# LSTM recurrence on two groups of segments: VectorE's order in the exact steps

## The chip, the cores and the metric

The kernel runs on the 8 cores of one Trainium2 chip, the same program on each, with no exchange between them. Each core belongs to one of two batch rows and writes one quarter of its 1024 tokens. The time is the device time of the slowest core, in microseconds, as the median of several runs.

## The reference

One layer chain on x (2 x 1024 x 256): an LSTM, a Mamba block, a hyperbolic attention block with adaLN, and a gated feed-forward network with ternary weights. The change touches only the LSTM:

```python
def step(carry, xw_t):
    prev_h, prev_c = carry
    a = xw_t + prev_h @ Wh          # Wh: 256 x 1024
    i = sigmoid(a[:, :H]); f = sigmoid(a[:, H:2*H])
    o = sigmoid(a[:, 2*H:3*H]); g = tanh(a[:, 3*H:])
    next_c = f * prev_c + i * g
    next_h = o * tanh(next_c)
    return (next_h, next_c), next_h
```

It is a strict recurrence over 1024 tokens. What comes behind it needs all of its h.

## The kernel before

**Stages.** A core first computes x times Wx for all tokens (`lstm_inputs`), then runs the recurrence (`lstm`), then a small block that compares the ends of segments, then Mamba, attention and the feed-forward network. The stages are separate blocks: the next one begins when every engine has left the one before.

**The recurrence in parallel.** The 1024 tokens are cut into 64 segments of 16 tokens, and all segments step together, each one starting 40 tokens early (`WARM`) from zero so that its state has converged when its own tokens begin. That is 56 steps. The 64 segments are two groups of 32 (`g` is 0 or 1). `halves` lists the half-steps in order: step 0 of group 0, step 0 of group 1, step 1 of group 0, and so on, 112 in all. Steps in which the first segments have nothing before them work on fewer columns (29 to 31 segments of a group in place of 32).

**Cheap and exact steps.** In the first 20 steps (`cheap`) h goes to TensorE as one float16 number, and only the high half of the weights is used. In the 36 exact steps, 72 half-steps, h is two float16 numbers, a high and a low part, and both halves of the weights are used. The products with the high and with the low part stand side by side in PSUM, so VectorE has to add them (`sums`, line 435) before ScalarE can take the gates. In the cheap steps `sums` does nothing.

**One exact half-step, engine by engine.** Every engine has its own instruction queue, worked off in order; semaphores tie them together.

- TensorE adds the parts of x times Wx (line 351) into the banks `ps_ifg` and `ps_o` of the group, waits for `X["h"]`, the low part of h (line 451), and then multiplies: 24 matmuls for i, f and g, 8 for o (line 370). In 12 of the half-steps it also computes columns for a later stage (line 484, `ps_ada`).
- VectorE sums i, f, g (`pre<-ps_ifg`, line 435) and o (`pre<-ps_o`, line 435), forms the two products of the cell (line 467, waits for the gates), and the new cell (line 472, waits for the products). Its `high` (line 443) writes the high part of h and waits for ScalarE's tanh of the cell (`tc`, line 405). Its `lower` (line 451) writes the low part and waits for GpSimd's float32 h (`hf`) and for the high part.
- ScalarE takes tanh of i, f, g (line 390, `gates`) and of o (line 395, `og`), copies the previous half-step's h into the history (line 493, last 16 steps), scales o (line 403, `og1`, shown as og<-og), and takes the tanh of the cell (line 405).
- GpSimd multiplies o and the tanh in float32 (line 421, `hf`).

**The order around the change.** It is written out by hand in the VectorE loop over `halves`. In the iteration of half-step n, `high` and `lower` belong to half-step n - 1, that is, to the other group.

Of the kernel before, what the change touches and what calls it, by code (L numbers as in the profile page):

```python
# [276 lines left out]
def lstm(nc, sems, A, xw, rest, low, wq, gate_scale, ident_s, hist, a_neg, differs, adaT):  # L277
# [9 lines left out]
    with ExitStack() as stack:  # L287
# [35 lines left out]
        def columns(j, g):  # L323

            shift = max(0, -(j // LEN))
            lo, hi = max(g * GS, shift), (g + 1) * GS
            return slice(lo, hi), slice(lo - g * GS, GS), j + shift * LEN, slice(lo - shift, hi - shift)

        def run(block, first, again):
# [4 lines left out]
            def both(i):  # L334

                return i >= cheap - 1
# [39 lines left out]
            def _(act):  # L376
# [8 lines left out]
                for n, (i, j, g) in enumerate(halves):  # L385
                    u, X, (seg, own) = i % 2, S[g], columns(j, g)[0:2]
                    source = {n: pre[:, KD * q0:KD * (q0 + q), seg] if i >= cheap else ps[g][n][:, 0, :, own] for n, q0, q in BANKS}
                    ready = {n: (X["pre_" + n], i + 1 - cheap) if i >= cheap else (X["sums_" + n], i + 1) for n, _, _ in BANKS}
                    act.wait_ge(*ready["ifg"])
                    nc.scalar.activation(gates[:, u, 0:3, :, seg], source["ifg"].rearrange("p (q k) s -> p q k s", k=KD),  # L390
                                         ACT.Tanh, scale=unscale).then_inc(X["ifg_gate"], 1)
                    act.wait_ge(*ready["o"])
                    if i:
                        act.wait_ge(X["og1"], i)
                    nc.scalar.activation(og[:, :, seg], source["o"], ACT.Tanh, scale=unscale).then_inc(X["o_gate"], 1)
                    if n:
                        keep(act, *halves[n - 1], not again)
                    act.wait_ge(X["o_gate"], i + 1)
                    if i:
                        act.wait_ge(X["h16"], i)  # L400
                        if both(i - 1):
                            act.wait_ge(X["hf"], i - max(cheap - 1, 0))
                    nc.scalar.activation(og1[:, :, seg], og[:, :, seg], ACT.Copy, scale=HALF, bias=HALF).then_inc(X["og1"], 1)
                    act.wait_ge(X["cell"], i + 1)
                    nc.scalar.activation(tc[:, :, seg], gates[:, 1 - u, 3, :, seg], ACT.Tanh, scale=0.5).then_inc(X["tc"], 1)  # L405
# [17 lines left out]
            @block.vector  # L423
            def _(dve):
                V = nc.vector

                def sums(i, j, g, n):

                    if i >= cheap:
                        X, (seg, own) = S[g], columns(j, g)[0:2]  # L430
                        _, q0, q = next(bank for bank in BANKS if bank[0] == n)
                        dve.wait_ge(X["sums_" + n], i + 1)
                        if i > cheap:
                            dve.wait_ge(X[n + "_gate"], i)
                        V.tensor_reduce(pre[:, KD * q0:KD * (q0 + q), seg], ps[g][n][:, :, :, own].rearrange("p h q s -> p q s h"),  # L435
                                        AX.X, ALU.add).then_inc(X["pre_" + n], 1)

                def high(i, j, g):

                    X, seg = S[g], columns(j, g)[0]  # L440
                    dve.wait_ge(X["og1"], i + 1)
                    dve.wait_ge(X["tc"], i + 1)
                    V.tensor_tensor(h16[:, 1 - i % 2, :, 0, seg], og1[:, :, seg], tc[:, :, seg], ALU.mult).then_inc(X["h16"], 1)  # L443

                def lower(i, j, g):

                    if both(i):
                        u, X, seg = i % 2, S[g], columns(j, g)[0]
                        dve.wait_ge(X["h16"], i + 1)
                        dve.wait_ge(X["hf"], i + 1 - max(cheap - 1, 0))  # L450
                        V.tensor_tensor(h16[:, 1 - u, :, 1, seg], hf[:, :, seg], h16[:, 1 - u, :, 0, seg], ALU.subtract).then_inc(X["h"], 1)  # L451

                if again:
                    shift_ends(dve)
                else:
                    for buffer in (gates[:, :, 3, :, :], h16[:, :, :, :, :]):
                        V.memset(buffer, 0.0).then_inc(init, 1)
                    dve.wait_ge(init, 2)
                for n, (i, j, g) in enumerate(halves):
                    u, X, seg = i % 2, S[g], columns(j, g)[0]  # L460
                    sums(i, j, g, "ifg")
                    if n:
                        high(*halves[n - 1])
                        lower(*halves[n - 1])
                    sums(i, j, g, "o")
                    dve.wait_ge(X["ifg_gate"], i + 1)
                    V.scalar_tensor_tensor(prod[:, :, :, seg], gates[:, u, 0:2, :, seg], 1.0, gates[:, u, 2:4, :, seg],  # L467
                                           ALU.add, ALU.mult).then_inc(X["prods"], 1)
                    dve.wait_ge(X["prods"], i + 1)
                    if j == 0 and not again:  # L470
                        dve.wait_ge(X["kept"], 2)
                    V.scalar_tensor_tensor(gates[:, 1 - u, 3, :, seg], prod[:, 1, :, seg], 0.5, prod[:, 0, :, seg],  # L472
                                           ALU.mult, ALU.add).then_inc(X["cell"], 1)
                high(*halves[-1])
                lower(*halves[-1])
                for X in S:
                    dve.wait_ge(X["h"], LEN - first - max(cheap - 1, 0))
# [20 lines left out]
        def shift_ends(dve):  # L498

            V = nc.vector  # L500
            V.tensor_copy(start_c[:, :, 1:], gates[:, 0, 3, :, 0:SEG - 1]).then_inc(shifted, 1)
            V.tensor_copy(start16[:, :, :, 1:], h16[:, 0, :, :, 0:SEG - 1]).then_inc(shifted, 1)
            V.memset(start_c[:, :, 0:1], 0.0).then_inc(shifted, 1)
            V.memset(start16[:, :, :, 0:1], 0.0).then_inc(shifted, 1)
            dve.wait_ge(shifted, 4)
            V.tensor_copy(gates[:, 0, 3, :, :], start_c[:, :, :]).then_inc(shifted, 1)
            V.tensor_copy(h16[:, 0, :, :, :], start16[:, :, :, :]).then_inc(shifted, 1)
            dve.wait_ge(shifted, 6)
# [1680 lines left out]
```

## Time and profile before

| what | value |
|---|---|
| median of 3 runs | 847.56 us (847.05 to 847.66) |
| profiled execution | 846.56 us, span 844.8 us on the slowest core |
| spans of the 8 cores | 841.9 to 844.8 us |
| busy: TensorE / VectorE / ScalarE / GpSimd | 597.3 / 649.9 / 384.9 / 335.0 us |
| VectorE idle before the sum of i, f, g | 22.5 us, ended by TensorE |

Busy time is that of an engine's own instructions. The recurrence is a part of the span that has to be read by itself: the shares of the whole span mix stages with different limits. The chain of waits of the page reaches back only over the last stages and doesn't come to the recurrence.

### The profile page before, as it was taken

What the parts mean: (1) busy time and instruction counts of PE and PEld (TensorE: products, weight loads), DVE (VectorE), ACT (ScalarE), POOL (GpSimd) and SP (SyncE); (2) the same over time, 40 slices, a digit from 0 to 9 for tenths busy, and PEclk for the clock granted to TensorE, in tenths of its full rate; (3) what the DMA queues carried; (4) which work ended last, traced back from release to release, by engine and by line L of the source; (5) the groups of instructions that cost most, each with busy time, mean ns of one, the idle gap of its engine ahead of it and who ended that gap; (6) DMA issues with size and microseconds to landing.
All of it is one profiled execution on the core that took longest, in us unless ns stands there. A gap on an engine that the chain in (4) does not pass through costs nothing. (4 is left out here: it accounts for less than half of the span.)

```text
span 844.8 us, 15169 instructions; the slowest of 8 cores (841.9 to 844.8 us)
## 1 busy us (share of the span) xinstructions
PE 597.3 (71%) x5444; PEld 364.6 (43%) x5444; DVE 649.9 (77%) x1149; ACT 384.9 (46%) x962; POOL 335.0 (40%) x303
## 2 busy tenths in 40 slices
PE   5958779877749867777638877677565695091998
PEld 2546678766623323222213433232433332071887
DVE  3956687888828999999999999999667476714733
ACT  2357655555535644257423333340243694523531
POOL 1630011111100468776755888876434400000332
PEclk9958999999969989877868889987867596585999
DMA  8120000000000000000000000000229800000000
GB/s 227 56 76 3 3 4 3 4 2 3 3 5 1 0 0 0 0 1 0 0 0 1 0 0 1 0 0 2 76 64 314 283 2 0 0 1 3 2 1 14
DMA packets 12917, 24.42 MB, mean 29 GB/s; under 512 B 3232, under 2 KB 7840, under 8 KB 12832
## 3 DMA queue, kind: packets, MB, share of 16 engines
q1 hardware_dynamic: 12832, 23.34, 8.6%
q8 instruction: 47, 0.77, 0.4%
q14 instruction: 38, 0.31, 0.1%
HBM read 23.07 MB, written 0.26 MB: 28 GB/s over the span
## 5 line engine op out<-in xcount | busy, mean ns | idle before, releaser
L980 POOL TENSOR_TENSOR hc<-hh,cb 128x512 f32<-128x512 f32 x126 | 226.6, 1820 | 123.3 <-DVE hh L1110 108.7
L851 PE MATMUL ps_y<-hc,ident 128*128 128x512 f32 x256 | 158.5, 736 | 17.3 <-POOL hc L980 17.0
L958 ACT ACTIVATE ab<-dt,a_neg 128x512 f32<-128x512 f32 x128 | 90.0, 718 | 99.5 <-DVE hh L1110 99.5
L1110 DVE TENSOR_TENSOR_SCAN hh<-ab,state,bx 128x512 f32<-128x512 f32 x64 | 106.1, 1703 | 0.2 <-POOL hc L980 0.2
L1110 DVE TENSOR_TENSOR_SCAN hh<-ab,bx 128x512 f32<-128x512 f32 x64 | 102.5, 1637 | 0.1
L851 PEld LDWEIGHTS ps_y<-hc,ident 128*128 128x128 f32 x256 | 56.7, 231 | 91.2 <-POOL hc L980 46.7
L421 POOL TENSOR_TENSOR hf<-og,tc 128x62 f32<-128x62 f32 (+2 forms) x74 | 23.7, 321 | 160.7 <-ACT tc L405 98.6
L370 PE MATMUL ps_ifg<-h,wq 128*128 128x64 f16 (+2 forms) x1728 | 62.7, 193 | 27.6 <-DVE h L451 27.5
L1083 DVE TENSOR_TENSOR bx<-uu,ps_b 128x2048 f32<-128x2048 f32 x32 | 72.3, 2259 | 0.1
L370 PEld LDWEIGHTS ps_ifg<-h,wq 128*128 128x128 f16 x1728 | 54.2, 98 | 36.1 <-DVE h L451 34.7
L764 PE MATMUL ps_b<-bc_parts,sel 128*128 128x512 bf16 x32 | 14.7, 459 | 65.1 <-DVE bx L1083 65.1
L435 DVE TENSOR_REDUCE pre<-ps_ifg 128x186 f32<-128x372 f32 (+2 forms) x72 | 39.8, 553 | 22.5 <-PE ps_ifg L370 22.5
L390 ACT ACTIVATE gates<-pre 128x186 f32<-128x186 f32 (+2 forms) x72 | 26.0, 361 | 43.6 <-DVE pre L435 43.6
L1946 PE MATMUL ps_gh<-g_in_bf,g_h 128*128 128x256 bf16 x384 | 42.1, 273 | 0.0
L764 PEld LDWEIGHTS ps_b<-bc_parts,sel 128*128 128x128 bf16 x32 | 3.3, 102 | 89.7 <-issue 89.7
L1997 POOL TENSOR_TENSOR g_rest<-g_full,g_in_bf 128x256 f32<-128x256 f32 x24 | 19.6, 820 | 51.9 <-ACT g_in_bf L1976 23.5
L1946 PEld LDWEIGHTS ps_gh<-g_in_bf,g_h 128*128 128x128 bf16 x384 | 37.6, 98 | 4.3
L203 PE MATMUL ps_in<-xT,wx 128*128 128x512 f32 x64 | 31.8, 643 | 8.6 <-DMA wx<-in_Wx 8.6
L443 DVE TENSOR_TENSOR h<-og,tc 128x60 f16<-128x60 f32 (+3 forms) x112 | 24.4, 218 | 15.6 <-ACT tc L405 15.6
L351 PE MATMUL ps_ifg<-xw,ident_s 128*128 128x180 bf16 (+3 forms) x112 | 29.3, 262 | 9.0 <-PEq L155 9.0
L467 DVE SCALAR_TENSOR_TENSOR prod<-gates 128x120 f32<-128x120 f32 (+3 forms) x112 | 31.5, 281 | 1.6 <-ACT gates L390 1.6
L405 ACT ACTIVATE tc<-gates 128x60 f32<-128x60 f32 (+3 forms) x112 | 28.6, 255 | 9.0 <-DVE gates L472 9.0
(354 smaller groups left out, 1312.9 us busy)
## 6 DMA issues: line engine op xcount, KB each, us to landing
g_h<-in_h1T SPq DMA_DIRECT2D x1, 4096.0 KB, 28.6
g_h<-in_h2T SPq DMA_DIRECT2D x1, 4096.0 KB, 37.6
w_f<-in_w_f SPq DMA_DIRECT2D x2, 1024.0 KB, 8.4
w_ada<-in_w_ada SPq DMA_DIRECT2D x1, 1536.0 KB, 7.3
xT<-in_xT SPq DMA_DIRECT2D x2, 512.0 KB, 8.8
wx<-in_Wx SPq DMA_DIRECT2D x2, 512.0 KB, 9.3
wh<-in_Wh SPq DMA_DIRECT2D x1, 1024.0 KB, 10.6
w_in<-in_w_in SPq DMA_DIRECT2D x1, 1024.0 KB, 7.6
```

The costliest lines, as they stand in the source:

```text
L203: last = nc.tensor.matmul(ps[:, i % RING, :], wx[:, k, g * P:(g + 1) * P], xT[:, k, tb * BANK:(tb + 1) * BANK], start=k == 0, stop=k == KD ...
L351: nc.tensor.matmul(ps[g][n][:, 0, :, own], ident_s[:, :], part[:, token, KD * q0:KD * (q0 + width), at], start=m == 0, stop=False, skip_gr ...
L370: last = nc.tensor.matmul(ps[g][n][:, :, q, own], wq[:, w, k, col:col + P], h16[:, u, k, :, seg], start=False, stop=k == KD - 1 and w == 1 ...
L405: nc.scalar.activation(tc[:, :, seg], gates[:, 1 - u, 3, :, seg], ACT.Tanh, scale=0.5).then_inc(X["tc"], 1)
L435: V.tensor_reduce(pre[:, KD * q0:KD * (q0 + q), seg], ps[g][n][:, :, :, own].rearrange("p h q s -> p q s h"), AX.X, ALU.add).then_inc(X["p ...
L467: V.scalar_tensor_tensor(prod[:, :, :, seg], gates[:, u, 0:2, :, seg], 1.0, gates[:, u, 2:4, :, seg], ALU.add, ALU.mult).then_inc(X["prods ...
L851: nc.tensor.matmul(ps_y[:, c, :], ident[:, :], hc[:, c, :], start=False, stop=n == DS - 1, skip_group_check=True).then_inc(S["y"], 1)
L958: nc.scalar.activation(ab[:, r % 2, c, :], dt[:, j, c, :], ACT.Exp, scale=a_neg[:, c, n:n + 1]).then_inc(S["ab"], 1)
L980: nc.gpsimd.tensor_tensor(hc[:, c, :], hh[:, r % 2, c, :], cb[:, r % 3, :], ALU.mult).then_inc(S["hc"], 1)
L1083: nc.vector.tensor_tensor(bx[:, r % 2, :, :], uu[:, j, :, :], ps_b[:, :].unsqueeze(1).broadcast_to([P, CI, L]), ALU.mult).then_inc(S["bx"], 1)
L1110: nc.vector.tensor_tensor_scan(hh[:, r % 2, c, :], ab[:, r % 2, c, :], bx[:, r % 2, c, :], state[:, n, c:c + 1] if j else 0.0, ALU.mult, A ...
L1946: last = nc.tensor.matmul(ps_h[:, (layer * FC + c) % 3, 0:OWN], weight(w)[:, k, c * P:(c + 1) * P], chunk(layer * FC + k)[:, p, :], start= ...
```

## The change

```diff
                 for n, (i, j, g) in enumerate(halves):
                     u, X, seg = i % 2, S[g], columns(j, g)[0]
-                    sums(i, j, g, "ifg")
                     if n:
                         high(*halves[n - 1])
                         lower(*halves[n - 1])
+                    sums(i, j, g, "ifg")
                     sums(i, j, g, "o")
                     dve.wait_ge(X["ifg_gate"], i + 1)
```

In each half-step VectorE's sum of i, f and g now comes after the high and low parts of the half-step before, directly ahead of the sum of o. Before, it came ahead of them. The instructions and what they wait for are the same.

## Rows read from the trace of the kernel before

**Rows 1.** Busy time by stretches: us, engines' busy time (instructions), granted clock, DMA share, GB/s.
```profile
78.00:84.00 6.00, 5.43 (x112) 4.48 (x109) 3.77 (x18) 4.74 (x23) 0.00 (x0) 0.52 0.02 4
96.00:236.00 140.00, 109.81 (x2778) 101.25 (x2778) 111.25 (x437) 76.85 (x325) 23.40 (x73) 1.00 0.01 3
```

**Rows 2.** Waits from 96 to 235 us: who, for whom, total us, times, longest.
```profile
DVE pre L435 <- PE ps_ifg L370: 22.5, 72, 0.5
PE ps_ifg L370 <- DVE h L451: 27.5, 60, 0.7
```

**Rows 3.** Timeline, one exact half-step: start, duration, engine, line, operation, idle before.
```profile
155.96 0.56 DVE L435 TENSOR_REDUCE pre<-ps_ifg 128x192 f32<-128x384 f32 x1 [0.32 <-PE ps_ifg L370]
...
156.07 0.32 POOL L421 TENSOR_TENSOR hf<-og,tc 128x62 f32<-128x62 f32 x1 [1.57 <-ACT og L403]
...
156.44 0.21 DVE L443 TENSOR_TENSOR h<-og,tc 128x62 f16<-128x62 f32 x1
...
156.68 0.22 DVE L451 TENSOR_TENSOR h<-hf,h 128x62 f16<-128x62 f32 x1
156.82 0.28 DVE L435 TENSOR_REDUCE pre<-ps_o 128x64 f32<-128x128 f32 x1
...
156.96 0.87 PE L370 MATMUL ps_ifg<-h,wq 128*128 128x62 f16 x24 [0.46 <-DVE h L451]
...
157.88 0.55 DVE L435 TENSOR_REDUCE pre<-ps_ifg 128x186 f32<-128x372 f32 x1 [0.31 <-PE ps_ifg L370]
```

**Rows 4.** Timeline, the last half-step of the recurrence.
```profile
232.67 0.56 DVE L435 TENSOR_REDUCE pre<-ps_ifg 128x192 f32<-128x384 f32 x1 [0.31 <-PE ps_ifg L370]
...
233.26 0.36 ACT L390 ACTIVATE gates<-pre 128x192 f32<-128x192 f32 x1 [0.61 <-DVE pre L435]
...
233.74 0.28 DVE L467 SCALAR_TENSOR_TENSOR prod<-gates 128x128 f32<-128x128 f32 x1
...
234.06 0.22 DVE L472 SCALAR_TENSOR_TENSOR gates<-prod 128x64 f32<-128x64 f32 x1
...
234.31 0.26 ACT L405 ACTIVATE tc<-gates 128x64 f32<-128x64 f32 x1
234.67 0.23 DVE L443 TENSOR_TENSOR h<-og,tc 128x64 f16<-128x64 f32 x1 [0.39 <-ACT tc L405]
234.70 0.37 POOL L421 TENSOR_TENSOR hf<-og,tc 128x64 f32<-128x64 f32 x1 [1.60 <-ACT tc L405]
...
235.18 0.23 DVE L451 TENSOR_TENSOR h<-hf,h 128x64 f16<-128x64 f32 x1 [0.28 <-POOL hf L421]
```

**Rows 5.** Timeline, the first gates of the recurrence.
```profile
53.01 0.32 ACT L390 ACTIVATE gates<-ps_ifg 128x174 f32<-128x174 f32 x1
...
53.44 0.28 DVE L467 SCALAR_TENSOR_TENSOR prod<-gates 128x116 f32<-128x116 f32 x1 [1.62 <-ACT gates L390]
```

**Rows 6.** Timeline, from the last cheap step into the exact ones.
```profile
95.00 0.25 ACT L405 ACTIVATE tc<-gates 128x60 f32<-128x60 f32 x1 [0.21 <-DVE gates L472]
...
95.40 0.35 POOL L421 TENSOR_TENSOR hf<-og,tc 128x60 f32<-128x60 f32 x1 [44.74 <-ACT tc L405]
...
95.85 0.22 DVE L451 TENSOR_TENSOR h<-hf,h 128x60 f16<-128x60 f32 x1 [0.28 <-POOL hf L421]
...
96.57 0.26 ACT L405 ACTIVATE tc<-gates 128x64 f32<-128x64 f32 x1 [0.69 <-DVE gates L472]
```

**Rows 7.** Line 435: duration in ns (min/median/max), first and last start, forms.
```profile
L435 DVE TENSOR_REDUCE pre<-ps_ifg x72: 531/556/558, 97.0 to 232.7; 128x192 f32<-128x384 f32 x52, 128x186 f32<-128x372 f32 x16, 128x180 f32<-128x360 f32 x4
```

**Rows 8.** Timeline, TensorE in a cheap step at the lower clock.
```profile
59.52 0.36 PE L351 MATMUL ps_ifg<-rest,ident_s 128*128 128x192 bf16 x1
...
59.68 0.25 PE L351 MATMUL ps_o<-xw,ident_s 128*128 128x64 bf16 x1
```

**Rows 9.** Groups of instructions from 96 to 236 us: count, busy us, mean ns, idle before.
```profile
L484 PE MATMUL ps_ada<-cond,w_ada 128*128 128x1 f32 x48 | 7.0, 250 | 0.0
```

## The prediction

> **What bounds the kernel now.** I read the table by stretches first, then who waited for whom inside the recurrence, then single half-steps in order of time. The table [rows 1] puts the exact steps into 96 to 236 us: a half-step is one group of one step, there are 72 of them (the count of VectorE's wait in [rows 2]), so a half-step takes about 1.91 us. TensorE is busy most of that stretch at its upper level of 2.4 GHz (granted 1.00), but it isn't simply full: it waits 27.5 us for line 451, the low part of h, and VectorE waits 22.5 us for TensorE's i, f and g sums, 0.31 us in each of the 72 half-steps [rows 2]. Two engines that wait for each other mean a loop. The reader is to find it in [rows 3], one half-step of group A in the first six rows (B is the other group):
>
> - 155.96: VectorE starts A's sum of i, f, g (0.56 us). 156.44: the high part of B's h, 0.48 later. 156.68: B's low part, 0.24 later.
> - 156.96: TensorE starts B's products, 0.28 after the low part began. 157.88: VectorE starts B's sum of i, f, g, 0.92 later.
>
> 0.48 + 0.24 + 0.28 + 0.92 = 1.92 us, the whole period. So one period now is: sum, high, low, TensorE, next sum. What is not in it is just as important. GpSimd's full-precision h of B is written from 156.07 to 156.39 [rows 3], under A's sum of i, f, g; so the cell, its tanh, and GpSimd are hidden behind TensorE and that sum. VectorE can start the sum because it is placed ahead of the high part, which would have to wait for the tanh.
>
> **The change part by part.** No instruction is added or removed, and no DMA is moved. For the cheap steps the sum of i, f, g is an empty call, so 40 half-steps of the first stage and everything before it keep their order. In the 72 exact half-steps VectorE's order becomes: high(B), low(B), sum ifg(A), sum o(A), products(A), cell(A), then high(A), low(A), sum ifg(B), and so on.
>
> What it frees: the low part no longer stands behind a 0.48 us sum. GpSimd's result is there at 156.39 and the low part starts at 156.68 [rows 3], so TensorE could at best start some 0.2 to 0.3 us earlier relative to GpSimd. What it adds: VectorE's queue is in order, and the instruction that follows the cell of A is now the high part of A, which waits for the tanh of that same cell, and then the low part of A, which waits for GpSimd. Queued behind these two are B's sums, on which ScalarE's gates, B's products and B's cell wait. The stretch from cell to low part has no cover left: neither the other group's sum nor its TensorE time lies beside it on VectorE. TensorE's sums for B are long complete by then, since its products start 0.28 after B's low part and that is a whole period earlier.
>
> The new period is therefore one serial round through VectorE, ScalarE and GpSimd, from one low part to the other group's low part. Step by step, start to start:
>
> - Low part to the next sum: 0.14. The row: low part 156.68, sum of o 156.82 [rows 3]; no wait between. The same gap is taken for the sum of i, f, g.
> - Sum ifg to gates on ScalarE: 232.67 to 233.26 = 0.59 [rows 4].
> - Gates to products: 233.26 to 233.74 = 0.48 [rows 4]. There VectorE may have been held a little by the sum of o. The one place where it stood idle for the gates is 53.01 to 53.44 = 0.43, with a 0.32 us activation out of PSUM instead of a 0.36 us one [rows 5]; with the 0.04 put back it is 0.47. I take 0.48, low end 0.43.
> - Products to cell: 233.74 to 234.06 = 0.32. Cell to tanh: 234.06 to 234.31 = 0.25 [rows 4].
> - Tanh to low part: 0.87 at the end of the recurrence, 234.31 to 235.18 [rows 4], and 0.85 at its first exact half-step, 95.00 to 95.85 [rows 6]. These are the two places where VectorE stands idle for it today, so they already have the new order's form: 0.36 to the high part, 0.39 to GpSimd's start, 0.37 of GpSimd, 0.11 to the low part. I take 0.87; the low end is 0.82, with GpSimd at the 0.32 that it shows when no high part runs beside it [rows 3].
>
> Sum: 0.14 + 0.59 + 0.48 + 0.32 + 0.25 + 0.87 = 2.65 us, against 1.91. All terms but the first are one unbroken chain in [rows 4], 232.67 to 235.18 = 2.51 us, which is the strongest evidence. The sum of o (starts 0.48 after that of i, f, g, needs 0.28) lies beside the gates; og and its scaling on ScalarE lie beside products and cell; they cost nothing. The copy into the history lies on ScalarE between them, in the last 32 half-steps, and in [rows 4] the tanh still starts 0.25 after the cell.
>
> Start and end: the low part of the last cheap half-step comes 0.87 after its tanh at 96.57 [rows 6], at 97.44. From it to the last low part are 72 periods: 97.44 + 72 x 2.65 = 288.24. Of the 72, 20 are narrower (16 with 62 columns, 4 with 60 [rows 7]); their sums and activations are shorter, by about 0.02 us at 62 and 0.06 at 60 over the chain, an estimate from 0.53 against 0.56 in the sum [rows 7] and 0.85 against 0.87 behind the tanh: 0.5 us off, 287.7. Before, that last low part starts at 235.18 [rows 4]. All later work waits for the end of this block, so it moves as one: +52.6 us. On the profiled execution's own 846.56 us (span 844.8) that is 899.1; the median of the runs, 847.56, lies 1.0 above the profiled one, so I say 900.
>
> Does GpSimd suffer from the high part beside it? The rows with both: high at 234.67 for 0.23, GpSimd at 234.70 for 0.37; without it GpSimd takes 0.32 [rows 3, 4]. So 0.05, already in the 0.87. The Trainium skill (SBUF — State Buffer, section "SBUF: two separate sides") says that a VectorE operation with two SBUF inputs and a GpSimd one that reads SBUF exclude each other: whichever starts first has the shared port pair for its whole instruction. By that rule GpSimd would move nothing until the high part is done, and the period would be about 0.15 us longer; the rows do not agree, since they show 0.05.
>
> TensorE's clock: granted 1.00 in the exact steps now, but 0.52 in one stretch of the cheap steps, close to the lower level of 1.2 GHz [rows 1]. No row tells whether 1.00 holds when the same work is spread over 2.65 us. Does a fall to 1.2 GHz hurt? At that level a 192-column matmul is followed 0.16 us later by the next [rows 8], 0.83 ns a column. A half-step has 32 matmuls of 64 columns (0.053 each, 1.71), three of 192 (0.48) and three of 64 (0.16): 2.35 us, under 2.65. The sums need only be there a period after the low part. So a low clock costs nothing but in the 12 half-steps that also compute ada columns. These have four more matmuls each, 48 in all with 7.0 us busy [rows 9], 0.58 a half-step and at most twice that at the low level: TensorE would fall behind by 2.35 + 0.58 - 2.65 = 0.28 to 0.87 each, 3 to 10 us over the 12. Low end 0.
>
> **The rivals.**
>
> 1. GpSimd held for the whole high part. For it: the two start within 0.03 of each other [rows 4]. Against: the two rows of that kind show 0.35 and 0.37, not 0.52 [rows 4, 6]. Price: 0.37 becomes 0.20 + 0.32 = 0.52, 0.15 x 72 = 11 us: 911. (This is the outcome of the Trainium skill's rule on SBUF — State Buffer, above.)
> 2. The clock falls and TensorE becomes the bound in the half-steps with ada columns: +7, 907. For it: the 0.52 of [rows 1]. Against: the slack of 0.3 us a half-step, and a whole half-step before the sum is wanted.
> 3. The waits pass quicker than their rows: 0.43 and 0.82 in place of 0.48 and 0.87, so 2.55 a period, 7 us less: 893.
> 4. The other side: the low part's earlier place wins. TensorE starts sooner, VectorE's 22.5 us of waiting for it [rows 2] vanish, and the kernel takes 825. That holds if the tanh and GpSimd's product are done when VectorE comes to the high part, that is, if 1.0 us (cell to GpSimd's end, 234.06 to 235.07 [rows 4]) passes elsewhere. The point that decides is which cell the high part belongs to: here it is the half-step just before, whose cell is VectorE's preceding instruction. So I see no place for the 1.0 us.
> 5. The order does not matter, because something outside VectorE's queue sets the period (or the order is not what runs): 847.6. Against: the loop of four terms accounts for 1.92 of 1.91.
>
> **How the numbers follow.** The forecast 900 has 0.72; quicker waits 0.11, GpSimd held 0.07, clock 0.05, faster 0.03, no change 0.02. The likeliest case alone gives 895 to 904 (0.07 us of period either way). The range takes in the quick waits and most of the dearer rivals: 890 to 909. A measurement of this kernel tells 0.2% from no change, 1.7 us: faster 0.03, same 0.02, slower 0.95.
>
> **What would show it.** Between 96 and 288 us, the sum of i, f, g should start 0.14 after the low part, in every exact half-step, and show no wait for TensorE (0 instead of 22.5 us). VectorE's new waits: the high part for the tanh about 0.4 x 72 = 28 us; the low part for GpSimd 0.28 x 72 = 20 us, the idle time before it in the row at 235.18 [rows 4]; the products for the gates about 0.3 x 72 = 22 us (the sum of o ends 0.90 after the low part's start, the products begin at 1.21). Period 2.65, with GpSimd at 0.35 to 0.37. TensorE's wait for the low part grows to over 60 us. Stages before 96 and behind the recurrence keep their length. The prediction is wrong if the period is under 2.5, if the sum still waits for TensorE, or if later stages change by more than 3 us.

## The result and the profile after

The changed kernel takes 896.09 us (median of 4 runs, 894.62 to 896.99), the kernel before 847.61 us on the same chip. The ratio is 1.0573, with a 95% interval of 1.0555 to 1.0591: +48.5 us. One of the four executions of the kernel before took 864.86 us, in a slower state of the chip, and is left out of the ratio. The forecast was 900, with 890 to 909.

| what | before | after |
|---|---|---|
| profiled execution / span | 846.56 / 844.8 us | 896.99 / 895.2 us |
| first to last low part (74 of them, 73 intervals) | 139.3 us | 186.8 us |
| period in the last steps | 1.91 us | 2.57 us |
| from the last low part to the end | 609.6 us | 613.0 us |
| TensorE's granted clock in the exact steps, slowest core | 1.00 | 0.92 |

The length from the first to the last low part is the cleanest measure here, because it leaves out all stages behind the recurrence. Before, it is 95.85 to 235.18 [rows 4, 6]; on the eight cores it was 139.3 to 140.4, after the change 186.8 to 187.1. So 47.5 of the 48.5 us lie in the exact steps. First, who waited for whom from 96 to 285 us in the changed kernel (us in total, times, longest):

```profile
PE ps_ifg L370 <- DVE h L451: 60.9, 61, 1.4
DVE h L443 <- ACT tc L405: 28.6, 73, 0.4
DVE h L451 <- POOL hf L421: 20.7, 73, 0.5
DVE prod L467 <- ACT gates L390: 16.8, 72, 0.2
```

VectorE's 22.5 us of waiting for TensorE [rows 2] are gone, and three waits of 66 us together have taken their place, each of them in (nearly) every half-step. TensorE now waits 60.9 us instead of 27.5. Next, one half-step of the changed kernel in order of time, from one low part to the next:

```profile
279.65 0.23 DVE L451 TENSOR_TENSOR h<-hf,h 128x64 f16<-128x64 f32 x1 [0.28 <-POOL hf L421]
279.79 0.55 DVE L435 TENSOR_REDUCE pre<-ps_ifg 128x192 f32<-128x384 f32 x1
280.26 0.28 DVE L435 TENSOR_REDUCE pre<-ps_o 128x64 f32<-128x128 f32 x1
280.37 0.36 ACT L390 ACTIVATE gates<-pre 128x192 f32<-128x192 f32 x1 [1.33 <-DVE pre L435]
...
280.77 0.29 DVE L467 SCALAR_TENSOR_TENSOR prod<-gates 128x128 f32<-128x128 f32 x1 [0.23 <-ACT gates L390]
...
281.10 0.22 DVE L472 SCALAR_TENSOR_TENSOR gates<-prod 128x64 f32<-128x64 f32 x1
281.35 0.26 ACT L405 ACTIVATE tc<-gates 128x64 f32<-128x64 f32 x1 [0.18 <-DVE gates L472]
281.71 0.23 DVE L443 TENSOR_TENSOR h<-og,tc 128x64 f16<-128x64 f32 x1 [0.39 <-ACT tc L405]
281.74 0.37 POOL L421 TENSOR_TENSOR hf<-og,tc 128x64 f32<-128x64 f32 x1 [2.20 <-ACT tc L405]
...
282.22 0.23 DVE L451 TENSOR_TENSOR h<-hf,h 128x64 f16<-128x64 f32 x1 [0.28 <-POOL hf L421]
```

The reader is to see that the column of start times is one chain with no branch. 0.14 to the sum, 0.58 to the gates, 0.40 to the products, 0.33 to the cell, 0.25 to the tanh, 0.87 to the next low part: 2.57 us. TensorE is nowhere in it. Its clock fell in parts of the exact steps, and the period did not follow. Busy time in two stretches (the eighth number from the left, behind the five engines, is the granted clock):

```profile
128.00:136.00 8.00, 4.64 (x122) 4.27 (x123) 5.19 (x20) 3.05 (x12) 1.11 (x3) 1.00 0.01 2
192.00:200.00 8.00, 5.98 (x126) 5.54 (x127) 5.18 (x20) 3.23 (x14) 1.12 (x3) 0.79 0.00 0
```

In the first stretch GpSimd's products start at 129.89, 132.46 and 135.01, in the second at 193.79, 196.34 and 198.91. Both times that is 2.56 us a half-step, at a granted 1.00 and at 0.79.

### The profile page after: what moved, and what is told of

The parts are those of the page before. It is cut to its first block and busy times, and to the rows that moved or that the text cites. A ratio compares the mean times of both kernels' runs of the same rounds, so it can differ in the third digit from the quotient of the medians.

```text
span 895.2 us, 15160 instructions; the slowest of 8 cores (889.3 to 895.2 us)
## 1 busy us (share of the span) xinstructions
PE 612.3 (68%) x5435; PEld 377.8 (42%) x5444; DVE 656.2 (73%) x1149; ACT 383.6 (43%) x962; POOL 337.7 (38%) x303
## 5 line engine op out<-in xcount | busy, mean ns | idle before, releaser
L370 PE MATMUL ps_ifg<-h,wq 128*128 128x64 f16 (+2 forms) x1728 | 69.9, 201 | 61.7 <-DVE h L451 61.3
L421 POOL TENSOR_TENSOR hf<-og,tc 128x62 f32<-128x62 f32 (+2 forms) x74 | 27.4, 370 | 204.5 <-ACT tc L405 119.1
L370 PEld LDWEIGHTS ps_ifg<-h,wq 128*128 128x128 f16 x1728 | 61.1, 103 | 70.7 <-DVE h L451 70.6
L764 PE MATMUL ps_b<-bc_parts,sel 128*128 128x512 bf16 x28 | 12.7, 454 | 55.7 <-DVE bx L1083 55.7
L1946 PE MATMUL ps_gh<-g_in_bf,g_h 128*128 128x256 bf16 x384 | 45.4, 285 | 0.0
L405 ACT ACTIVATE tc<-gates 128x60 f32<-128x60 f32 (+3 forms) x112 | 28.6, 255 | 21.7 <-DVE gates L472 21.6
```

The costliest lines, as they stand in the source:

```text
L370: last = nc.tensor.matmul(ps[g][n][:, :, q, own], wq[:, w, k, col:col + P], h16[:, u, k, :, seg], start=False, stop=k == KD - 1 and w == 1 ...
L1946: last = nc.tensor.matmul(ps_h[:, (layer * FC + c) % 3, 0:OWN], weight(w)[:, k, c * P:(c + 1) * P], chunk(layer * FC + k)[:, p, :], start= ...
```

## The experiments

Twelve runs followed, in three jobs, each on a chip of its own; one of them is the changed kernel once more. On these chips the kernel before took 856.2 to 856.3 us instead of 847.6, in part for a reason that the third and fourth experiments show. So times are compared within a job. Lengths of the recurrence are compared across jobs, but where TensorE is on the path only at the same granted clock.

**Half of the change: only the high part ahead of the sum.**

```diff
+                    if n:
+                        high(*halves[n - 1])
                     sums(i, j, g, "ifg")
                     if n:
-                        high(*halves[n - 1])
                         lower(*halves[n - 1])
```

> Half of the change: only the high part goes ahead of the sum of i, f, g; the low part stays behind it. Theory (VectorE's in-order queue turns two overlapping loops into one serial round): the round is now sum ifg to gates 0.58, gates to products 0.40, to cell 0.33, to tanh 0.25, to high part 0.36, to the next sum 0.15 = 2.07 us against 1.91, with GpSimd's product and the low part back under the sum of i, f, g. 0.16 x 72 = +12 us: 859 to 860. VectorE's wait for TensorE in front of the sum is gone, its wait in front of the low part too. Rival A (each of the two moves carries half of the loss): +24, 872. Rival B (only the low part's place matters): 848.

862.65 us, 6.5 above the kernel before by the medians; by the ratio, 1.0118 (1.0060 to 1.0175), it is 10, with one execution of 871.89. The time alone is too loose to tell the 12 expected from half of it. First to last low part is 150.1 to 150.9 on the eight cores, at a granted 1.00 on the core shown here. VectorE and its neighbours in that kernel's timeline:

```profile
160.19 0.22 DVE L443 TENSOR_TENSOR h<-og,tc 128x62 f16<-128x62 f32 x1 [0.39 <-ACT tc L405]
160.22 0.37 POOL L421 TENSOR_TENSOR hf<-og,tc 128x62 f32<-128x62 f32 x1 [1.67 <-ACT og L403]
160.33 0.55 DVE L435 TENSOR_REDUCE pre<-ps_ifg 128x192 f32<-128x384 f32 x1
160.80 0.21 DVE L451 TENSOR_TENSOR h<-hf,h 128x62 f16<-128x62 f32 x1
...
162.26 0.23 DVE L443 TENSOR_TENSOR h<-og,tc 128x64 f16<-128x64 f32 x1 [0.39 <-ACT tc L405]
```

The period is 162.26 - 160.19 = 2.07, the expected figure (2.05 to 2.07 over the recurrence). VectorE waits for the tanh, but not for GpSimd: its product (to 160.59) lies under the sum of i, f, g again. So the loss divides as the theory says and not in halves: putting the high part ahead costs 150.1 - 139.3 = 10.8 us, since it makes the round serial but a short one; putting the low part ahead as well adds 36.7, since it takes GpSimd's cover too and holds the next sum behind it.

**The other direction: the low part behind the sum of o.** The order is sum ifg, high, sum o, low.

> The other direction: the order is sum ifg, high, sum o, low. Theory (the loop before is sum 0.48, high, low 0.24, TensorE 0.28, next sum 0.92): the low part comes 0.15 + 0.21 after the high part in place of 0.24, so 0.12 more a half-step, 2.03 against 1.91: +9 us, 856. VectorE still waits for TensorE in front of every sum of i, f, g. Rival (the low part's place behind the sum cost nothing, TensorE's start is not on the path): 847 to 848.

862.01 us, ratio 1.0069 (1.0047 to 1.0090), +5.9 us where 9 were expected. In the stretch of core 0 where the clock was granted at 1.00:

```profile
197.69 0.56 DVE L435 TENSOR_REDUCE pre<-ps_ifg 128x192 f32<-128x384 f32 x1 [0.46 <-PE ps_ifg L370]
198.17 0.21 DVE L443 TENSOR_TENSOR h<-og,tc 128x64 f16<-128x64 f32 x1
...
198.50 0.22 DVE L451 TENSOR_TENSOR h<-hf,h 128x64 f16<-128x64 f32 x1
...
199.68 0.56 DVE L435 TENSOR_REDUCE pre<-ps_ifg 128x192 f32<-128x384 f32 x1 [0.45 <-PE ps_ifg L370]
```

The low part comes 0.33 behind the high part in place of 0.24, and the period is 1.99 in place of 1.91: what the low part loses, the period loses. That confirms the loop read from [rows 3], in which the low part's place behind the sum sets TensorE's start. The size was 0.08 and not 0.12, as the step from the sum of o to the low part is 0.20 and the one ahead of it 0.13. 0.08 x 72 is 5.8 us. First to last low part is longer than that alone would make it, 147.8 to 148.8, because about half of these half-steps ran at a granted 0.81, where the period was 2.07.

**The new order in the last 32 half-steps alone.**

```diff
+                    if j < 0:
+                        sums(i, j, g, "ifg")
                     if n:
                         high(*halves[n - 1])
                         lower(*halves[n - 1])
+                    if j >= 0:
+                        sums(i, j, g, "ifg")
                     sums(i, j, g, "o")
```

> The new order in the last 16 steps alone (32 of the 72 exact half-steps), the old one in the others. Theory (a serial round of 2.57 us in place of 1.91 for each half-step in the new order): 0.66 x 32 = +21 us: 869. The first 40 exact half-steps keep 1.91, TensorE's clock in them stays at 1.00. Rival (something that comes once, or the clock's fall, makes the loss): not in proportion, below +10 or near +48.

876.93 us, ratio 1.0243 (1.0223 to 1.0263), +20.8 us against the kernel before in the same job; expected +21. Its clock was another than expected, and that is the useful part. On core 0, busy time in one stretch, then two starts of the sum in the old order and two low parts in the new one:

```profile
140.00:172.00 32.00, 29.38 (x648) 28.49 (x646) 24.48 (x97) 16.67 (x64) 5.10 (x16) 0.81 0.01 3
...
173.02 0.55 DVE L435 TENSOR_REDUCE pre<-ps_ifg 128x186 f32<-128x372 f32 x1 [0.40 <-PE ps_ifg L370]
...
175.01 0.56 DVE L435 TENSOR_REDUCE pre<-ps_ifg 128x192 f32<-128x384 f32 x1 [0.41 <-PE ps_ifg L370]
...
177.64 0.23 DVE L451 TENSOR_TENSOR h<-hf,h 128x64 f16<-128x64 f32 x1 [0.28 <-POOL hf L421]
...
180.21 0.23 DVE L451 TENSOR_TENSOR h<-hf,h 128x64 f16<-128x64 f32 x1 [0.28 <-POOL hf L421]
```

At a granted 0.81 the old order has a period of 1.99, not 1.91, and VectorE waits 0.40 for TensorE instead of 0.31. The new order has its 2.57 as ever. So the proportion came out, but the expected 1.91 in the first 40 half-steps did not.

**The changed kernel on such a chip.** No edit.

> The changed kernel once more, beside the others on one chip. In the run with the new order in the last 16 steps alone, TensorE's granted clock was 0.81 in the old-order half-steps and their period 2.00 instead of 1.91, so the old order feels TensorE's clock. Theory (TensorE is off the new order's round): first to last low part is 187 whatever the clock, so on a chip where the kernel before takes about 856 the changed one takes 896 to 900, and the price of the change falls from +48 to about +41. Rival (clock on the path of both): 904.

899.53 us, ratio 1.0484 (1.0443 to 1.0526): +43.3 us by the medians, +41 by the ratio, as expected. Its clock by stretch and its low parts on the slowest core (duration in ns, first and last start):

```profile
96.00:140.00 44.00, 32.72 (x680) 30.54 (x681) 27.83 (x105) 17.22 (x68) 6.27 (x17) 0.72 0.01 2
140.00:180.00 40.00, 31.40 (x636) 29.39 (x633) 25.29 (x94) 15.55 (x62) 5.93 (x16) 0.81 0.01 2
...
L451 DVE TENSOR_TENSOR h<-hf,h x74: 221/225/227, 95.9 to 282.7; 128x64 f16<-128x64 f32 x53, 128x62 f16<-128x62 f32 x16, 128x60 f16<-128x60 f32 x5
```

First to last low part is 186.8, the same as at a granted 0.92. So TensorE is on the path of the old order and off that of the new one, and the price of the change depends on the clock: +48 where the clock holds, 41 to 43 where it doesn't. What the kernel before loses on these chips in the exact steps is about 0.08 x 72 = 6 us, an estimate from the period of the run above, since it has no trace there. That doesn't account for all of its 8.6 us; the stages behind the recurrence are longer too (612.5 to 615.3 in this run against 606.1 to 613.0 for the same kernel in its first run), which I didn't take apart.

**GpSimd taken out of the round.** In the new order VectorE makes the float32 product itself, between high and low part, and GpSimd's loop is empty.

```diff
-                for i, j, g in halves:
+                for i, j, g in ():
...
+                        V.tensor_tensor(hf[:, :, seg], og1[:, :, seg], tc[:, :, seg], ALU.mult).then_inc(X["hf"], 1)
                         dve.wait_ge(X["h16"], i + 1)
                         dve.wait_ge(X["hf"], i + 1 - max(cheap - 1, 0))
                         V.tensor_tensor(h16[:, 1 - u, :, 1, seg], hf[:, :, seg], h16[:, 1 - u, :, 0, seg], ALU.subtract)
```

> The new order, with the float32 product of o and the tanh made by VectorE between high and low part instead of by GpSimd. Theory (tanh, GpSimd and low part stand bare on the round): tanh to low part becomes 0.36 + 0.15 + 0.24 = 0.75 instead of 0.87, the round 2.45 instead of 2.57: 9 us less than the changed kernel's 896, so 887. Rival (VectorE's own work bounds the new order): the added instruction costs 0.15 x 72 = 11 us: 907.

896.16 us, ratio 1.0475 (1.0457 to 1.0492), where 887 was expected. The length here is taken from the product of line 453: 95.2 to 278.7 on one core, 183.5 against 186.8. That is 3.3 us, not 9:

```profile
161.58 0.26 ACT L405 ACTIVATE tc<-gates 128x64 f32<-128x64 f32 x1 [0.18 <-DVE gates L477]
161.94 0.23 DVE L443 TENSOR_TENSOR h<-og,tc 128x64 f16<-128x64 f32 x1 [0.39 <-ACT tc L405]
162.08 0.22 DVE L453 TENSOR_TENSOR hf<-og,tc 128x64 f32<-128x64 f32 x1
162.40 0.23 DVE L456 TENSOR_TENSOR h<-hf,h 128x64 f16<-128x64 f32 x1
```

The rival falls: one more VectorE instruction a half-step made the round shorter, so VectorE's own work doesn't bound it. But tanh to low part is 0.82 and not 0.75, because the low part starts 0.32 behind an instruction of 0.22 on its own engine. In [rows 3] it starts 0.24 behind the high part of 0.21. Both are waits on VectorE's own result; the difference, 0.10 against 0.03 after its end, asked for an explanation.

**Where does the 0.07 come from?** In the changed kernel VectorE starts 0.04 after the end of the gates (280.73 to 280.77), but 0.10 after the tanh (281.61 to 281.71) and 0.11 after GpSimd (282.11 to 282.22). The products have one wait, the other two have two. In the code of high and low part the event that comes last is also the one that is written last. In [rows 3] it is not: there the low part's last event is the high part, written first. Three kernels in the new order test that, the first with one wait at the high part, the second with a second, long fulfilled wait ahead of the products, the third with all pairs written the other way round:

```diff
 # one wait
-                    dve.wait_ge(X["og1"], i + 1)
                     dve.wait_ge(X["tc"], i + 1)
 # two waits
+                    dve.wait_ge(S[halves[n - 1][2]]["og1"], halves[n - 1][0] + 1)
                     dve.wait_ge(X["ifg_gate"], i + 1)
 # swapped: high part, low part (and GpSimd's product like the high part)
+                    dve.wait_ge(X["tc"], i + 1)
                     dve.wait_ge(X["og1"], i + 1)
-                    dve.wait_ge(X["tc"], i + 1)
...
+                        dve.wait_ge(X["hf"], i + 1 - max(cheap - 1, 0))
                         dve.wait_ge(X["h16"], i + 1)
-                        dve.wait_ge(X["hf"], i + 1 - max(cheap - 1, 0))
```

> The new order, and the high part waits for the tanh alone (ScalarE works in order, so the scaled o is there before it). In the changed kernel VectorE starts 0.04 after the end of the gates where it has one wait, but 0.10 after the tanh and 0.11 after GpSimd where it has two. Theory W (a second wait costs 0.06 to 0.07 when the later event is the one written last): tanh to high part 0.36 becomes 0.29, in the 72 exact half-steps and the 40 cheap ones: 7 to 8 us off 896, 888; first to last low part 186.9 becomes 182. Rival (how long VectorE has stood idle, or which engine is waited for, decides): no change, 896.

> The new order, and a second wait, fulfilled long before, stands ahead of the products' wait for the gates. Theory W: gates to products 0.40 becomes 0.46 to 0.47: first to last low part 186.9 becomes 191.5, and 901 in place of 896. Rival: no change.

> The new order, with the two waits of the high part, of the low part and of GpSimd's product written the other way round, so that the event that comes last is waited for first. Theory W in the form 'the order of two waits decides' expects 0.07 less at each of the three places: 0.2 a half-step, 15 us, and 3 us in the cheap steps: 878. In the form 'two waits cost, in whatever order' it expects 896.

| kernel | us | first to last low part | ratio to before |
|---|---|---|---|
| one wait | 895.18 | 183.4 | 1.0462 (1.0436 to 1.0488) |
| two waits | 908.83 | 192.5 | 1.0636 (1.0579 to 1.0694) |
| swapped | 888.70 | 176.3 | 1.0383 (1.0358 to 1.0408) |

The second wait ahead of the products, in the timeline of that kernel:

```profile
161.23 0.36 ACT L390 ACTIVATE gates<-pre 128x192 f32<-128x192 f32 x1 [1.33 <-DVE pre L435]
...
161.69 0.29 DVE L469 SCALAR_TENSOR_TENSOR prod<-gates 128x128 f32<-128x128 f32 x1 [0.30 <-ACT gates L390]
```

Gates to products went from 0.40 to 0.46, and 192.5 - 186.9 = 5.6 us is 0.08 a half-step. The time is 8 us above the expected 901. 2.7 of them are an estimate for the 38 cheap half-steps, which have the added wait too: their period is 1.15 instead of 1.08, and the first low part comes at 96.8 to 98.6. The rest was not taken apart. The swapped waits:

```profile
159.12 0.26 ACT L405 ACTIVATE tc<-gates 128x64 f32<-128x64 f32 x1 [0.19 <-DVE gates L472]
159.41 0.22 DVE L443 TENSOR_TENSOR h<-og,tc 128x64 f16<-128x64 f32 x1 [0.32 <-ACT tc L405]
159.45 0.35 POOL L421 TENSOR_TENSOR hf<-og,tc 128x64 f32<-128x64 f32 x1 [2.08 <-ACT tc L405]
...
159.84 0.23 DVE L451 TENSOR_TENSOR h<-hf,h 128x64 f16<-128x64 f32 x1 [0.21 <-POOL hf L421]
```

Tanh to high part 0.29 (was 0.36), to GpSimd 0.33 (was 0.39), GpSimd's end to the low part 0.04 (was 0.11). Two waits in the other order cost nothing that can be seen, so it's the order and not the number. GpSimd's product has more than two: behind the pair its code also waits for the group's last low part and, in the last 32 half-steps, for the history, both fulfilled long before. The tanh moved there from the second place to the first. So what costs is that the last event isn't the one written first; it needn't be written last. 10.5 us came off the recurrence, 0.15 a half-step and not the expected 0.2; the high part's 0.07 isn't on the path, as GpSimd's product is the later of the two.

The kernel with one wait shortened the recurrence by 3.5 us, not by 5: what counts there is GpSimd's product, which still started 0.39 behind the tanh but ran 0.32 beside a high part that was ahead by 0.10, instead of 0.37. And the 3 us that I expected from the cheap steps with one wait or swapped waits did not come: first low parts stay at 93 to 96 us. There the products wait for the gates right behind the high part, and start 0.21 behind it instead of 0.15, so the high part's 0.07 is no gain.

The Trainium skill (Perfetto Trace Analysis, section "Identifying Dependency Chains") says that an instruction that waits on several engines may have separate wait instructions inserted ahead of it. The timelines fit that, if the last event then has to pass one more step. But the high part's two events both come from ScalarE, and which of the waits becomes a separate instruction, no row shows; the cause of the 0.07 stays open, its condition is shown.

**The swapped waits in the kernel before.**

> The kernel before, with the two waits of high part, low part and GpSimd's product written the other way round (the later event first). In the exact steps the high part never waits bare and the low part's later event (the high part) is now written last: the low part may start 0.07 later, +5 us at most, if that is how it goes; in the 40 cheap half-steps the high part waits bare for the tanh: 0.07 x 40 = 3 us less. Theory of the wait order: between -3 and +2 us against the kernel before, with the low part 0.24 or 0.31 behind the high part deciding which. Rival: no change anywhere.

861.31 us, ratio 1.0047 (1.0030 to 1.0065). That is 4 to 5 us slower, outside the expected -3 to +2, but at the place named:

```profile
188.97 0.21 DVE L443 TENSOR_TENSOR h<-og,tc 128x64 f16<-128x64 f32 x1
...
189.29 0.23 DVE L451 TENSOR_TENSOR h<-hf,h 128x64 f16<-128x64 f32 x1
```

The low part comes 0.32 behind the high part, not 0.24: here the high part is the last event, and now it is written last. 0.07 x 72 = 5 us, as found, and the period is 1.99 at a granted 1.00 and 2.07 at 0.81, each 0.07 to 0.08 above the old order's. The 3 us of the cheap steps did not come here either: their period is 1.09 with either order of waits. The kernel before had the right order of waits for its own order of work.

**Shortening the loop of the kernel before.** If the old period is sum, high, low, TensorE, it can be cut where TensorE's products and VectorE's sum touch. In the exact steps g gets a PSUM bank of its own:

```diff
+        EXACT = (("if", 0, 2), ("g", 2, 1), ("o", 3, 1))
...
+                    banks = EXACT if i >= cheap else BANKS
-                    for n, q0, width in BANKS:
+                    for n, q0, width in banks:
...
-                    sums(i, j, g, "ifg")
+                    sums(i, j, g, "if")
+                    sums(i, j, g, "g")
                     if n:
                         high(*halves[n - 1])
                         lower(*halves[n - 1])
                     sums(i, j, g, "o")
```

> The order of the kernel before, with g's sums in a PSUM bank of their own in the exact steps: VectorE sums i and f (256 elements) while TensorE still works on g, then g (128). Theory (the loop before is sum 0.48, high and low 0.24 + 0.28, TensorE 0.92 to the sum): the sum may start after 16 of the 24 matmuls, 0.25 earlier, and costs one instruction more, 0.08: the loop is 0.35 + 0.21 + 0.24 + 0.28 + 0.67 = 1.75 us against 1.91. 0.16 x 60 = 9 us; the 12 half-steps with ada columns stay near 1.91. 838, or 9 under the kernel before on the same chip. Rival (TensorE itself, with nine small matmuls for x times Wx in place of six, or VectorE's longer work becomes the bound): no gain, 847 or above.

847.25 us beside 856.23, ratio 0.9908 (0.9875 to 0.9940): 8 to 9 us faster than the kernel before on the same chip, where 9 were expected. Where the clock was granted at 1.00:

```profile
188.09 0.42 DVE L445 TENSOR_REDUCE pre<-ps_ifg 128x128 f32<-128x256 f32 x1
...
188.43 0.28 DVE L445 TENSOR_REDUCE pre<-ps_g 128x64 f32<-128x128 f32 x1
188.63 0.21 DVE L453 TENSOR_TENSOR h<-og,tc 128x64 f16<-128x64 f32 x1
...
188.88 0.22 DVE L461 TENSOR_TENSOR h<-hf,h 128x64 f16<-128x64 f32 x1
...
189.16 0.64 PE L376 MATMUL ps_ifg<-h,wq 128*128 128x64 f16 x16 [0.28 <-DVE h L461]
...
189.84 0.42 DVE L445 TENSOR_REDUCE pre<-ps_ifg 128x128 f32<-128x256 f32 x1
```

0.34 + 0.20 + 0.25 + 0.28 + 0.68 = 1.75 us, the expected sum term by term. At a granted 0.81 it was 1.81. The 12 half-steps with ada columns took 1.98 there.

**Two additions to it.** With the swapped waits as well:

> g's sums in their own bank and the swapped waits together. The cheap half-steps give 3 us; the first low part comes at 92.5 instead of 95.5. In the exact ones GpSimd's product comes near the high part, so which event is last at the low part is open: 844 (cheap steps' gain alone) if nothing is lost, 849 if the low part starts 0.07 later in each half-step.

850.63 us, ratio 0.9918 (0.9888 to 0.9948); first to last low part 136.7 to 137.2 against 133.0 to 134.0 without: the low part lost its 0.07 again, as in the kernel before. The first low part came at 95.2 to 96.4, not at 92.5, so the cheap steps gave nothing. And with the ada matmuls spread over 24 half-steps:

> As the run before, with the ada columns' matmuls spread over 24 half-steps, two in each, instead of four in each of 12. With the split bank the 12 half-steps take 1.98 in place of 1.81 us, as TensorE (products 1.05, ada 0.6, x times Wx 0.4) bounds them. Theory: two matmuls fit into TensorE's idle 0.2 to 0.3 us, 0.17 x 12 = 2 us less than the run before. Rival (ada's cost is not on the path, or is moved to 24 half-steps): the same time.

851.05 us, ratio 0.9939 (0.9907 to 0.9972): from the time nothing can be told. The traces can tell, on the six cores that had a granted 0.81 as in the run before it. There the 12 half-steps with four ada matmuls had a period of 1.97 at the median, and the 24 with two have 1.87 to 1.88, the same as those without. Without the first two half-steps, in which the clock differed, the recurrence is 131.8 to 131.9 against 133.0 to 133.1: 1.2 us of the expected 2. The split bank with the waits as they were has the shortest recurrence.

## Why the prediction was right, and where it missed

- **What bounds the kernel before.** The loop of four terms held: moving one of them (the low part behind the sum of o) moved the period by what it lost, and cutting two of them gave the 1.75 us worked out. Not foreseen: because TensorE is one of the four, the period was 1.99 and not 1.91 at a granted 0.81, in the experiments.
- **One serial round.** Shown. The round went as written, each wait in its place, and half of the change gave 2.07 us, as the same terms predict. GpSimd's product is on it: a kernel without it had a shorter round although VectorE did more.
- **Low part to sum, 0.14.** Measured 0.14.
- **Sum to gates, 0.59.** Measured 0.58.
- **Gates to products, 0.48: the step that failed.** Measured 0.40, below even the low end of 0.43. The row taken, 233.26 to 233.74 [rows 4], is not this wait: there VectorE had issued the sum of o at 233.54, and the products came 0.20 behind it, when VectorE was free. I noted that it "may have been held a little", and kept the number. The bounding row at 53.44 [rows 5] is the first such instruction of the stage; it took 0.42 from the gates' start in the changed kernel too, and I don't know what its extra 0.07 is. The row of the sum of o, and then a better row from the same trace, as any cheap half-step has it:

```profile
233.54 0.28 DVE L435 TENSOR_REDUCE pre<-ps_o 128x64 f32<-128x128 f32 x1
...
93.00 0.31 ACT L390 ACTIVATE gates<-ps_ifg 128x192 f32<-128x192 f32 x1
...
93.34 0.29 DVE L467 SCALAR_TENSOR_TENSOR prod<-gates 128x128 f32<-128x128 f32 x1
```

  0.34, with a 0.31 activation: 0.03 behind its end. With the 0.36 activation of the exact steps that is 0.39. A gap can't be shorter than a wait that lies in it, so the shortest one found bounds the wait from above.
- **Products to cell 0.32, cell to tanh 0.25, tanh to low part 0.87.** Measured 0.33, 0.25, 0.87. The two bare places in the trace of before were the right ones to read.
- **The sum.** 2.65 against 2.57: 0.08 x 72 = 5.8 us too much, all of it from the gates' term. 52.6 - 5.8 = 46.8, and 47.5 was measured; with it the forecast would have been 894. The 0.7 left is in no term of the sum: three half-steps take 2.81 to 2.90 us in place of 2.57, the same three on every core and in both runs of the changed kernel, 0.9 us in all. What holds them up stays open.
- **GpSimd beside the high part.** It took 0.37 at the median of 74, against 0.32 before, as read. The Trainium skill's rule (SBUF — State Buffer, section "SBUF: two separate sides"), by which whichever of the two starts first holds the shared port pair for its whole instruction, was not met here: GpSimd, 0.03 behind a high part of 0.23, took 0.05 more, and 0.10 behind it nothing more.
- **TensorE's clock.** It did fall, to 0.92 on average and 0.79 in stretches, and cost nothing: 2.56 us a half-step at 1.00 and at 0.79. In its second run it was 0.81 between 140 and 180 us, where the ada columns are, and the length stayed 186.8, so that rival's 3 to 10 us did not come either. Its condition, the lower level in the ada half-steps, was met only in places: two half-steps in a row on core 5 of the changed kernel, at a granted 0.53 and 0.50 among the ada columns, took 2.54 and 2.57, although TensorE was busy through all of the second. Five in a row at 0.50 to 0.60, on core 5 of the kernel with a second wait, did cost something, as the rival has it:

```profile
143.90:146.50 2.60, 2.60 (x40) 2.56 (x41) 1.66 (x7) 1.03 (x4) 0.38 (x1) 0.50 0.00 0
...
158.00:160.90 2.90, 2.90 (x42) 2.84 (x40) 1.62 (x7) 1.01 (x4) 0.56 (x2) 0.50 0.00 0
...
164.34 0.55 DVE L435 TENSOR_REDUCE pre<-ps_ifg 128x186 f32<-128x372 f32 x1 [0.44 <-PE ps_ifg L370]
```

  The first line is the changed kernel, the others are the kernel with the second wait. There the last two of the five took 2.76 and 3.15 instead of 2.62, and VectorE waited for TensorE once. So the slack of the new round covers a short fall to the lower level, not one that lasts through the ada columns.
- **The waits.** High part for the tanh 28.6 us (28 expected), low part for GpSimd 20.7 (20), products for the gates 16.8 (22, the failed term again), the sum for TensorE 0, TensorE for the low part 60.9 (over 60).
- **Later stages.** They were to change by less than 3 us. On the slowest core of the changed kernel they took 613.0 against 609.6; between cores and runs they vary from 606 to 619 us without any change to them, so this test was set too tight.

## What to carry to other kernels

On an in-order engine, look at what stands behind a wait, not only at what the moved instruction gains: an instruction that waits for the result of the one just before it stops everything behind it, and work of the other group is the cover for that wait. When a stretch's cover goes, its length can be read where the trace already shows it bare, at the beginning and the end of the loop. But a start-to-start gap is a wait only if the engine stood idle before it; check what it did until then.

## What the runs showed of the hardware

- **The order of two waits.** An instruction of VectorE or GpSimd with more than one wait started 0.05 to 0.07 us later when the event that came last was not the wait written first: 0.10 to 0.11 instead of 0.03 to 0.04 behind the end on VectorE, 0.13 instead of 0.08 on GpSimd. Written first, it cost nothing. Over a recurrence of 72 half-steps that was worth 10.5 us in the changed kernel, and cost 5 us where it was turned the wrong way.
- **The clock's price is in the loop, not in the engine.** The same fall from 1.00 to about 0.8 cost the old order 0.08 us a half-step and the new one nothing. In the kernel before, the four half-steps granted 0.57 to 0.72 (the first two on two of the eight cores) took 2.2 to 2.5 us in place of 1.9, while half-steps of the changed kernel at 0.50 kept their 2.57. So the ratio of the two kernels was 1.057 in one job and 1.048 in another.
- **GpSimd and VectorE on the same data.** GpSimd's 128x64 product took 0.37 when it started 0.03 behind VectorE's high part, 0.35 to 0.36 at 0.04, and 0.32 at 0.10.
